# Order of the score pairs in a two-layer attention kernel: pair first in slots 2 to 7, K evacuated by ScalarE

### What does this kernel compute?

```python
ada = silu(c) @ W_ada + b_ada
shift_msa, scale_msa, gate_msa, shift_mlp, scale_mlp, gate_mlp = split(ada, 6, axis=-1)
h = layernorm(x) * (1 + scale_msa) + shift_msa
q, k, v = split(h @ W_qkv + b_qkv)                 # 16 heads x 9
attn = softmax(q @ k.T / 3)                        # 128 x 128 per head
x = x + gate_msa * ((attn @ v) @ W_proj + b_proj)
h = layernorm(x) * (1 + scale_mlp) + shift_mlp
x = x + gate_mlp * (gelu(h @ W_fc1 + b_fc1) @ W_fc2 + b_fc2)
# a second block of the same form, with its own weights
```

### Which lines change?

In slots 2 to 7 of both layers the engines run a new list, `pair_slot`. On TensorE it begins with `pair_x`, followed by the transposes of the attention output, of h, of Q and of K, the second transpose of the output and qkv; then comes `pair_y`. Before, the transposes of K, h, Q and of the attention output came ahead of `pair_x`, and qkv and the second output transpose stood between the pairs. On ScalarE the slot begins with the first exponential; the copies of K^T out of PSUM are ScalarE's for batches 3 to 7 (before: 5 and 6), and the copies of V and the split of the next layer's qkv weights stand later. VectorE has those K copies no more, and in slots 2 to 4 `low_qk` stands after the second maximum. In slot 1 of layer two TensorE begins with fc2 of batch 6 and then `pair_x`. The amount of computation is unchanged.

```diff
@@ both
         def k_on_scalar(b):
-            return GB < b < B - 1
+            return 2 < b
+        def pair_first(i):
+            return 2 <= i < B
@@ scalar
+            def pair_slot(l, i):
+                q0, n0 = 2 * B * l, B * l
+                exp_half(n0 + i - 1, 0)
+                for q in transposes(i)[0:1] if not late_transposes(i) else []:
+                    evac_ht(q0 + q, n0 + q)
+                if i + 1 < B:
+                    evac_q1(n0 + i + 1)
+                    evac_kt(n0 + i + 1)
+                evac_o(n0 + i - 2)
+                if i + 2 < B:
+                    act.wait_ge(qkv_done, n0 + i + 3)
+                    cast_qk(n0 + i + 2)
...
+                exp_half(n0 + i - 1, 1)
+                evac_q2(n0 + i)
...
+                if i < B - 3:
+                    copy_v(n0 + i + 2)
+                evac_ot(n0 + i - 1)
@@ vector
+            def pair_slot(l, i):
+                q0, n = 2 * B * l, B * l + i
+                normalise(n - 2)
+                neg_max(i, n, 1)
+                split_max(n)
...
+                if i + 1 < B:
+                    neg_max(i + 1, n + 1, 0)
...
+                gate(n - 2, i - 2)
+                if i < B - 3:
+                    low_qk(n + 2)
+                for q in norms(i + 1):
+                    stats(l, q)
@@ tensor, slot
+                if l > 0 and i == 1:
+                    fc2(l - 1, GB + 2, n - 1 - B + GB + 2)
+                    pair_x(i, n)
                 if 0 <= i + 1 < B:
                     transpose_k(l, i + 1, n + 1)
...
-                if l > 0 and i == 1:
-                    fc2(l - 1, GB + 2, n - 1 - B + GB + 2)
...
-                if 0 < i < B and (l > 0 or i > 1):
-                    pair_x(i, n)
@@ tensor
+            def pair_slot(l, i):
+                q0, n = 2 * B * l, B * l + i
+                pair_x(i, n)
+                transpose_ot(l, i - 2, n - 2)
+                if i == B - 1:
+                    fc1(l, 0, 0, (0,))
+                for q in transposes(i)[0:1] if not late_transposes(i) else []:
+                    pe.wait_ge(lo_done, n - i + q)
+                    transpose_h(q0 + q)
+                if i + 1 < B:
+                    transpose_q(i + 1, n + 1)
+                    if i == B - 2:
+                        keep_warm(b6, 2)
+                    transpose_k(l, i + 1, n + 1)
+                for q in late_transposes(i):
+                    pe.wait_ge(ht_evac, q0 + q)
+                    transpose_h(q0 + q)
+                transpose_o(n - 2)
+                if i + 2 < B:
+                    qkv(l, i + 2, q0 + i + 2, n + 2)
+                pair_y(i, n)
+                if i == B - 1:
+                    fc1(l, 0, 0, (1,))
+                transpose_q2(i, n)
+                project(l, i - 2, n - 2)
+                for q in transposes(i)[1:]:
+                    pe.wait_ge(lo_done, n - i + B)
+                    pe.wait_ge(ht_evac, q0 + q)
+                    transpose_h(q0 + q)
+                for half in range(2):
+                    values(i - 1, n - 1, half)
```

More of the change, by code:

```diff
@@ L579, in slot @@
                 q0, n0 = 2 * B * l, B * l
[L580 to L584, removed]
+                if i == 1:
+                    exp_half(n0 + i - 1, 0)
+                for q in transposes(i)[0:1]:
                     if q < B:
@@ L593, in slot @@
                     evac_q1(n0 + i + 1)
[L594 to L598, removed]
+                if 1 < i <= B:
                     exp_half(n0 + i - 1, 0)
-                for q in late_transposes(i):
-                    evac_htm(q0 + q, n0 + q - B)
                 if 0 <= i + 2 < B:
@@ L615, in slot @@
                     nc.scalar.activation(table[:], mhalf[:], ACT.Gelu_apprx_tanh)
-                elif 1 <= i <= B - 4 or i >= B - 1:
+                elif i == 1 or i == LAST:
                     for q in split_norms(i)[0]:
@@ L626, in slot @@
                     high_part(q0 + norms(i)[1])
+            def pair_slot(l, i):
+                q0, n0 = 2 * B * l, B * l
+                exp_half(n0 + i - 1, 0)
+                for q in transposes(i)[0:1] if not late_transposes(i) else []:
[7 more added lines that the diff above has]
+                    cast_qk(n0 + i + 2)
+                    if i == B - 3:
+                        copy_v(n0 + i + 2)
+                for q in late_transposes(i):
+                    evac_htm(q0 + q, n0 + q - B)
+                exp_half(n0 + i - 1, 1)
+                evac_q2(n0 + i)
+                if i <= B - 4 or i == B - 1:
+                    for q in split_norms(i)[0]:
+                        high_part(q0 + q)
+                if i >= B - 2 and l + 1 < L:
+                    if i == B - 2:
+                        act.wait_ge(qkv_done, n0 + B)
+                    high_weights(i - B + 2, l + 1, raw_q, wq, 3 * C, raw_q_in, wq_hi)
+                for q in transposes(i)[1:]:
+                    evac_htm(q0 + q, n0 + q - B)
+                if i < B - 3:
+                    copy_v(n0 + i + 2)
+                evac_ot(n0 + i - 1)
                 for q in split_norms(i)[1] if i == B - 4 else norms(i) if B - 4 < i < B - 1 else []:
@@ L685, in _ @@
                 for i in range(1 if l == 0 else 0, LAST + 1):
-                    slot(l, i)
+                    if pair_first(i):
+                        pair_slot(l, i)
+                    else:
+                        slot(l, i)
                 q0, n0 = 2 * B * l + B, B * l
@@ L846, in slot @@
                 q0, n = 2 * B * l, B * l + i
-                if 0 <= i + 1 < B and not k_on_scalar(i + 1) and (l > 0 or i > 1):
+                if 0 <= i + 1 < B and not k_on_scalar(i + 1) and (l > 0 or i > 1) and i != 1:
                     evac_kt(n + 1)
@@ L854, in slot @@
                     neg_max(i, n, 1)
-                    if l == 0 and i == 1:
+                    if i == 1:
                         evac_kt(n + 1)
@@ L877, in slot @@
                 for q in norms(i + 1) if i < LAST else [2 * B - 1]:
+                    stats(l, q)
[4 more added lines that the diff above has]
+                split_max(n)
+                for q in split_norms(i)[0]:
+                    if q >= B:
+                        scale_mlp(q0 + q, l, q - B)
+                        shift_mlp(q0 + q, l, q - B)
+                if i == B - 3:
+                    low_qk(n + 2)
+                if i + 1 < B:
+                    neg_max(i + 1, n + 1, 0)
+                for q in split_norms(i)[1]:
+                    scale_mlp(q0 + q, l, q - B)
+                    shift_mlp(q0 + q, l, q - B)
+                gate(n - 2, i - 2)
+                if i < B - 3:
+                    low_qk(n + 2)
+                for q in norms(i + 1):
                     stats(l, q)
@@ L1208, in slot @@
                     transpose_h(q0 + 2)
+                if l > 0 and i == 1:
+                    fc2(l - 1, GB + 2, n - 1 - B + GB + 2)
+                    pair_x(i, n)
                 if 0 <= i + 1 < B:
                     transpose_k(l, i + 1, n + 1)
-                elif i == B - 1:
-                    fc1(l, 0, 0, (0,))
                 if l > 0 and i == 0:
                     transpose_q(1, n + 1)
-                for q in transposes(i)[0:1] if (l == 0 or i > 0) and not late_transposes(i) else []:
+                for q in transposes(i)[0:1] if l == 0 or i > 0 else []:
                     if 1 <= q <= B:
@@ L1240, in slot @@
                     qkv(l, i + 2, q0 + i + 2, n + 2)
[L1241 to L1248, removed]
                 if 0 <= i - 2 < B:
```

### What does the profiler show before the change?

One profiled execution on the slowest core, in us unless ns is written; L12 is line 12 of the kernel. 1 busy time (PEld: TensorE's weight loads), 2 busy tenths in 40 slices (PEclk: granted clock), 3 DMA queues, 4 the chain that ended last, 5 costly groups with the idle time before them and its releaser, 6 DMA issues.

```text
span 168.5 us, 5045 instructions
## 1 busy us (share of the span) xinstructions
PE 154.9 (92%) x1825; PEld 128.0 (76%) x1825; DVE 115.6 (69%) x309; ACT 118.4 (70%) x236; POOL 93.8 (56%) x258
## 2 busy tenths in 40 slices
PE   7798989999999999999899889999999999999993
PEld 5466777887886778789668778778778788788893
DVE  6578778897798775369237977887978776335122
ACT  3348888898997687973768466989997676962420
POOL 8565558878827478687777355466644046560000
PEclk9999999999999999999999999999999999999999
DMA  5954842243330740033000003330330000001101
GB/s 118 283 187 97 322 106 77 67 109 75 107 105 4 174 138 2 4 105 127 0 0 4 2 0 83 105 107 23 90 107 4 0 4 0 4 0 37 35 21 53
DMA packets 10135, 12.15 MB, mean 72 GB/s; under 512 B 879, under 2 KB 9719, under 8 KB 10111
## 3 DMA queue, kind: packets, MB, share of 16 engines
q1 hardware_dynamic: 9790, 11.76, 24.0%
q10 hardware_dynamic: 320, 0.07, 0.2%
HBM read 11.01 MB, written 0.81 MB: 70 GB/s over the span
## 4 chain that ended last, share of the span: by engine, by line
PE 62%; POOL 11%; DVE 11%; issue 6%; ACT 6%; DMA 2%; POOLq 0%; DVEq 0%; ACTq 0%
PE S L1027 10%; DVE nm L797 8%; PE bank L1173 8%; PE bank L1097 8%; PE S L1154 5%; PE bank L991 4%; PE bank L1126 4%; PE bank L1081 4%; PE bank L970 4%; PE bank L981 3%; PE bank L1007 3%; PE bank L1112 2%; POOL rstd L396 2%; POOL HS L412 2%; PE bank L1183 2%
## 5 line engine op out<-in xcount | busy, mean ns | idle before, releaser
L797 DVE TENSOR_REDUCE nm<-S 128x8 f32<-128x1024 f32 x32 | 39.0, 1220 | 1.8 <-PE S L1018 1.3
L536 ACT ACTIVATE Pr<-S 128x1024 f32<-128x1024 f32 x32 | 32.8, 1026 | 6.5 <-PE S L1027 5.8
L412 POOL TENSOR_TENSOR HS<-hf,HS 128x128 fp32r<-128x128 f32 x28 | 13.3, 476 | 37.3 <-ACT HS L488 37.2
L1027 PE MATMUL S<-Q2T,KT 32*128 32x128 f32 x256 | 21.1, 282 | 3.1 <-DVE nm L797 3.1
L1027 PEld LDWEIGHTS S<-Q2T,KT 32*128 32x128 f32 x256 | 17.0, 185 | 9.3 <-ACT Pr L536 5.9
L1173 PE MATMUL bank<-w,GE 128*128 128x144 f32 (+1 forms) x160 | 23.2, 294 | 0.8 <-issue 0.5
L1173 PEld LDWEIGHTS bank<-w,GE 128*128 128x128 f32 (+1 forms) x160 | 20.6, 190 | 2.0 <-issue 0.7
L1018 PE MATMUL S<-KT,Q1T 27*128 27x128 f32 x256 | 19.8, 283 | 0.0
L396 POOL TENSOR_TENSOR rstd<-veps,mhalf 128x1 f32<-128x1 f32 x32 | 17.6, 550 | 2.7
L1097 PE MATMUL bank<-Pr,V 128*32 128x128 f32 x512 | 17.5, 276 | 0.2 <-ACT Pr L536 0.2
L1154 PE MATMUL S<-HTM,w 128*128 128x512 f32 x64 | 17.5, 409 | 0.0
(11 more groups left out here) (114 smaller groups left out, 335.8 us busy)
## 6 DMA issues: line engine op xcount, KB each, us to landing
MOD<-ada_scratch SPq DMA_DIRECT2D x12, 432.0 KB, 3.7
MOD<-ada_scratch SPq DMA_DIRECT2D x2, 864.0 KB, 6.0
wada<-in_w_ada SPq DMA_DIRECT2D x4, 216.0 KB, 5.1
raw<-in_w_fc SPq DMA_DIRECT2D x2, 288.0 KB
w<-in_w_fc SPq DMA_DIRECT2D x2, 288.0 KB
out_x<-X SPq DMA_DIRECT2D x8, 72.0 KB, 1.6
raw_q<-in_w_qkv SPq DMA_DIRECT2D x2, 216.0 KB
X<-in_x SPq DMA_DIRECT2D x1, 360.0 KB, 5.8
```

The costliest lines, as they stand in the source:

```text
L412: nc.gpsimd.tensor_tensor(hs[:, LO_A:LO_A + P], h[:, 0:P], hs[:, 0:P].bitcast(F32), ALU.subtract)
L536: nc.scalar.activation(Pr[:, half * HALF:(half + 1) * HALF], S2[:], ACT.Exp, scale=SCALE).then_inc(exp_done[half], 1)
L797: nc.vector.tensor_reduce(nm[:, n % 2, half * H // 2:(half + 1) * H // 2], s1_bank(b, half)[:].rearrange("p (h t) -> p h t", t=T), AX.X, A ...
L1027: last = nc.tensor.matmul(S2[:, k * BANK + g * T:k * BANK + (g + 1) * T], KT[r, n % 3, c], Q2T[r, c], start=True, stop=True)
```

### How fast was the old version?

| | before |
|---|---|
| time, median of 3 runs | 169.45 us (169.28 to 170.15) |
| time of the profiled execution | 170.26 us |
| its span | 168.5 us |
| TensorE matmul busy | 154.9 us (92%) |
| ScalarE busy | 118.4 us (70%) |
| VectorE busy | 115.6 us (69%) |
| GpSimd busy | 93.8 us (56%) |
| chain that ended last | PE 62%, POOL 11%, DVE 11%, issue 6%, ACT 6% |

### Faster or slower?

The edit saved 1.0% of the run time.

| | before | after |
|---|---|---|
| time, median (range) | 169.72 us (169.28 to 170.15, 4 runs) | 168.02 us (167.46 to 168.17, 4 runs) |
| ratio to before, 95% interval | | 0.9895 (0.9877 to 0.9913) |
| time and span of the profiled execution | 170.26, 168.5 us | 167.46, 165.6 us |

The change makes the kernel 1.7 us faster. The profiled execution before lies just above its range and the one after at the bottom of its own, so their spans differ by 2.9 us. Of that, 0.60 us is there before slot 2 of layer one, where nothing had been changed; the slots have to be compared among themselves.

The account below looks back on a forecast made before the run. TensorE was taken to bound the touched slots together with one wait for VectorE's maximum, met 11 times for 3.1 us. About 0.2 us kept in each of 11 slots, 2.2 us in all, gave 167.3 us, range 165.2 to 170.2 us.

Parts of the forecast that it names:

- The mechanism: Slots the change touches: over 2 us of matrix work behind pair x cover the maximum's 1.4 us; at most 3.1 us won.
- ScalarE eating a part of the gain: Between the pairs: pair y waits for the last of ScalarE's copies, at about the moment TensorE finishes the moved work.
- the exponential and three copies at 2.8 us: ScalarE between the pairs: exponential 1.03 us, and copies of h, Q and K each taken at 0.59 us.
- The strongest case against: ScalarE limits the slot: 6 more K copies add 3.5 us, 173.0 us; slower by over 0.5% given 0.17.
- about 0.2 us in each of 11 slots: Slots 2 to 6 of both layers and slot 1 of layer two: gain kept, 2.2 us in all.
- slot 7 brings nothing: Slot 7: no gain, since its maximum isn't waited for.
- 1.4 us to cover: Between the pairs: the maximum on VectorE, 1.24 us, and 0.14 us until pair y begins.
- a normalisation that had been named but not priced: VectorE between the pairs: the maximum also stands behind a normalisation waiting for the output transpose; no size given.
- The stage between the layers: GpSimd stage between layers one and two: begins earlier by what layer one wins, and is not longer.

Follow-up runs that it names:

- the second trace of the kernel after: The changed kernel itself run once more, nothing altered, on the same chip as the run with the fc1 pieces moved: 167.82 us, ratio to before 0.9889.

### Why was the prediction right, and where it was uneven?

The forecast was 167.3 us, 2.2 us off; measured were 168.02 against 169.72 us, 1.7 us off (a second set of rounds: 167.82 against 169.81, 2.0 us).

**The mechanism held.** It was said that TensorE bounds a slot of 6.06 us except for one wait between its two groups of score matmuls (pair x and pair y), where it is idle for 0.25 us until VectorE has taken the row maximum of pair x, and that matrix work moved behind pair x covers this. This is the main cause of the measured gain: slot 3 of layer two fell to 5.82 us, by 0.24 us, and between the pairs of slots 2 to 5 the wait is gone in both layers. With the maximum cut to half of its length, slots 2 to 8 of layer two lost 1.16 us in the kernel before and only 0.09 us in the kernel after: what the short maximum wins there, the new order has already won. The Trainium skill, "Perfetto Trace Analysis", section "Optimization Strategy", advises finding the gaps on the engine that bounds, what semaphore they wait on, and making those dependencies start sooner or complete faster. The trace agrees: the short maximum completes faster and brings that slot 3 to 5.86 us. The new order is a third way, other work ahead of the wait, and brings it to 5.82.

**K on ScalarE is no gain and no loss by itself.** Given alone to the kernel before, it left the time at 169.84 against 169.79 us. The forecast counted on ScalarE eating a part of the gain, since pair y waits for its copies. In slot 2 of layer two, read row by row, it ate nothing: K's copy ended at 104.87 us and TensorE's own qkv at 104.99. The margin is 0.12 us, and the copy of h ended only 0.05 us before qkv began, so this step was close to failing. It had put the exponential and three copies at 2.8 us, the sum of their lengths; from the start of the exponential to the end of K's copy it was 104.87 - 102.49 = 2.38 us, as each row starts before the one ahead of it has ended (the copy of h at 103.42, the exponential until 103.52). With 2.8 us pair y would have waited. The strongest case against, ScalarE as the new limit at 173.0 us, did not come.

**The term that was mis-sized is "about 0.2 us in each of 11 slots".** It was taken as even; it is not. Measured from second exponential to second exponential, before and after:

- Layer two, slots 2 to 6: 0.38, 0.24, 0.24, 0.33 and 0.50 us, more than forecast; slots 7 and 8 together lose 0.05 us, where it was said that slot 7 brings nothing.
- Slot 6 was counted like the others, but its wait stayed: 0.30 and 0.29 us in the two layers, 0.32 before. The maximum was taken as 1.4 us to cover; it ended 2.1 us after pair x, behind a normalisation that had been named but not priced. The moved work lasts 2.5 us in slot 2 and only 2.0 us in slot 6, which has no qkv. That slot 6 still became 0.50 us shorter does not come from a hidden maximum then.
- Slot 1 of layer two: nothing. TensorE waits there 0.41 us for the copy of h behind the exponential, where it had waited about as long for the maximum; with that slot put back in its old order the kernel took 167.84 us against 168.02, too close to tell apart.
- Layer one, slots 2 to 8: 0.68 us, where layer two has 1.64. Slots 2 to 4 gain 0.22 to 0.25 us each, slot 5 only 0.04 us, slot 6 0.51 us, and slots 7 and 8 give back 0.58 us. The forecast looked only at the wait between the pairs and not at what the first pair and the output transpose need now that they begin the slot. They meet a gate and a maximum on VectorE that stand behind a normalisation, and this waits for GpSimd, which in layer one alone also splits the fc1 weights. TensorE is idle 0.39 us in slot 5 and 0.85 us at the start of slot 7. With two pieces of that split moved into GpSimd's idle time, both waits vanished, layer one took 40.74 instead of 41.31 us, and the kernel 167.03 us against 167.82 in the same rounds.

**The stage between the layers** was said to begin earlier by what layer one wins and to be no longer. So it was: 34.06 us before, 34.11 and 34.07 after, 34.09 with the pieces moved.

What stays open: slots 6 to 8 move their pairs against each other, so that single figures there (a gain of 0.50 us in slot 6) are a shift as well as a gain; only their sums are firm. The same sum over slots in the trace of the kernel before may be slow by some 0.15 us per layer: the trace of the kernel with only K moved has 41.83 and 42.31 us with the same waits, although its timed median is the same. Where the gain beyond the named waits comes from is open too. In slots 2 to 6 of layer two the waits add up to 1.29 us before, one of 0.29 us is still there after, and the slots became 1.69 us shorter (1.39 us from the trace with only K moved to the second trace of the kernel after). The lists of all three engines changed together, and apart from K's copies no run took them one by one.

### What carries over to other kernels?

When the engine that bounds waits once per period for another engine, the idle time in the trace at that wait, times the number of waits, gives the size of what a reordering can win; here it was 3.1 us, and 1.7 to 2.0 us were won. It is no strict bound for each stage: the slots of layer two gained somewhat more than their waits. Before counting it in every period, look at what the moved instructions themselves wait for: an instruction that had slack late in the period may have none at its start, and a helper engine with extra work in some periods can take the gain back exactly there. Shortening the suspected operation in both versions of a kernel and comparing stage by stage, not by total time, tells whether a reordering has hidden it.

### What did the runs show that was not expected?

Cutting the row maximum from 1.22 to 0.69 us won 2.0 to 2.2 us even in the kernel after, whose slots of layer two had hidden it, since it stands on the chain at the start of layer two (0.64 us) and in layer one (0.72 us). And GpSimd, idle for 3.84 us at one wait in slot 5 of layer one, held TensorE up by 0.85 us two slots later through a piece of 2.13 us that did not have to stand where it stood: an engine at 56% busy time was on the path.
